# Four indirect transfers in flight, counted on four semaphores

## The edit

Before, the scatters of one half count on one semaphore and wait for nothing between them; the gathers count in batches of four, and a batch's semaphore comes round after 16 gathers. After, both use four semaphores in turn. An indirect transfer waits until the transfer four before it has landed, VectorE waits for each gathered tile by its own count, and the slot loads of a half wait for all four of the scatters' semaphores.

```diff
-def scatter(g, m, slots_d, rows8, xn2, slots_filled):
+FLOW = 4
+def scatter(pool, g, m, slots_d, rows8, xn2, slots_filled):
     for i in range(m * S, (m + 1) * S):
         for k in range(8):
+            n = i * 8 + k
+            if n >= FLOW:
+                pool.wait_ge(slots_filled[n % FLOW], 16 * (n // FLOW))
             at_k = bass.IndirectOffsetOnAxis(ap=rows8[:, i * 8 + k:i * 8 + k + 1], axis=0)
             g.indirect_dma_start(out=slots_d[m // 2][:, :], out_offset=at_k, in_=xn2[:, i, :], in_offset=None)\
-                .then_inc(slots_filled[m // 2], 16)
+                .then_inc(slots_filled[n % FLOW], 16)
...
             def load(s):
                 if s % GROUPS == 0:
-                    sp.wait_ge(slots_filled[s // GROUPS], 16 * HT * 8)
+                    for n in range(FLOW):
+                        sp.wait_ge(slots_filled[n], 16 * HT * 8 // FLOW * (s // GROUPS + 1))
...
                 if m >= BACK:
                     pool.wait_ge(added, m - BACK + 1 + S)
-                if m >= RUN and m % BATCH == 0:
-                    pool.wait_ge(back_in[m % RUN // BATCH], 16 * BATCH * (m // RUN))
+                if m >= FLOW:
+                    pool.wait_ge(back_in[m % FLOW], 16 * (m // FLOW))
...
-                                             in_offset=at_k).then_inc(back_in[m % RUN // BATCH], 16)
+                                             in_offset=at_k).then_inc(back_in[m % FLOW], 16)
...
-            def add_back(q, half, c, waits=True):
+            def add_back(q, half, c):
                 i, k = c % S, 7 - c // S
                 m = q * PAIRS + half * RUN + c
                 dve.wait_ge(added, m + 1)
-                if waits and c % BATCH == 0:
-                    dve.wait_ge(back_in[c // BATCH], 16 * BATCH * (2 * q + half + 1))
+                dve.wait_ge(back_in[c % FLOW], q * (16 * PAIRS // FLOW) + half * (16 * RUN // FLOW) + 16 * (c // FLOW + 1))
```

More of the change, by code:

```diff
@@ L132, in build @@
         groups_due = keep("groups_due", [1, NCHUNK, 8], U32)
-        w_loaded, slots_filled = sem("w_loaded"), [sem(f"slots_filled{h}") for h in range(HALVES)]
+        w_loaded, slots_filled = sem("w_loaded"), [sem(f"slots_filled{n}") for n in range(FLOW)]
         bank = [whole.enter_context(nc.psum_tensor(f"bank{n}", [P, 512], F32)) for n in range(8)]
@@ L332, in attention @@
                              "sh_added"))
-        RING, X_RING, BACK, BATCH = 4, 8, 32, 4
+        RING, X_RING, BACK = 4, 8, 32
         LAST = HALVES * GROUPS
@@ L351, in attention @@
         y_out = [sem(f"slot_y_out{n}") for n in range(RING)]
-        back_in = [sem(f"back_in{n}") for n in range(RUN // BATCH)]
+        back_in = [sem(f"back_in{n}") for n in range(FLOW)]
         slot_xT_ps, slot_xT_ready, up_ps, gate_ready, hid_ready, hidT_ps, hidT_ready, down_ps, slot_y_ready = (
@@ L984, in slots_out @@
                 pool.wait_ge(rows_ready, m + 1)
-                scatter(g, m, slots_d, rows8, xn2, slots_filled)
+                scatter(pool, g, m, slots_d, rows8, xn2, slots_filled)
             def bias(f):
```

## What the kernel has to compute

```python
def _mlp(x, gw, uw, dw):
    return _silu(x @ gw.T) * (x @ uw.T) @ dw.T

x = x + attention(_layernorm(x))
h = _layernorm(x).reshape(T, H)                                   # T = 2048, H = 128
rw = _route(h, gate_w, gate_bias)                                 # (T, 64): 8 weights a row, the rest 0
expert_out = jax.vmap(lambda g, u, d: _mlp(h, g, u, d))(Wg, Wu, Wd)   # 64 experts, 88 wide
routed = jnp.einsum('eth,te->th', expert_out, rw)
x = x + routed + _mlp(h, Sg, Su, Sd)                              # and a shared expert, 176 wide
```

## The kernel as it stood

| what | before |
|---|---|
| median of 3 runs | 537.95 us (536.75 to 540.57) |
| the profiled execution, its time | 540.51 us |
| its span in the trace | 538.7 us |
| mean granted TensorE clock | 0.849 of full speed |
| TensorE matmul busy | 428.9 us (80%) |
| VectorE busy | 362.7 us (67%) |
| GpSimd busy | 302.0 us (56%) |
| of it the 128 scatters (L98) | 128.3 us |
| of it the 128 gathers (L426) | 127.8 us |
| DMA queue of GpSimd, share of 16 engines | 19.0% |

### Its profile

The page is one execution under the profiler, slowest core; times in us unless marked ns, Lnnn a source line. Parts: engine busy times, 40 slices in busy tenths (PEclk is TensorE's granted clock), DMA queues, the critical chain, the costliest instruction groups (busy, mean ns, idle before and its releaser), DMA issues.

```text
span 538.7 us, 12133 instructions
## 1 busy us (share of the span) xinstructions
PE 428.9 (80%) x3688; PEld 350.0 (65%) x3689; DVE 362.7 (67%) x1008; ACT 267.4 (50%) x483; POOL 302.0 (56%) x364
## 2 busy tenths in 40 slices
PE   5493699799988895868314779999999999999930
PEld 2242655594666454757114769999999999997520
DVE  6968036686689687975951864888766666666742
ACT  5873146457645744023204457777666656563200
POOL 8850211023100057777777777777777774777874
PEclk9797559959986798566757899999999999999975
DMA  7289926958790129156998247667677776754142
GB/s 197 56 331 261 280 67 233 168 127 308 219 102 2 40 62 245 58 117 145 296 268 285 94 166 230 228 219 224 222 231 227 229 228 209 222 183 154 46 109 57
DMA packets 107996, 96.20 MB, mean 179 GB/s; under 512 B 34482, under 2 KB 82866, under 8 KB 107954
## 3 DMA queue, kind: packets, MB, share of 16 engines
q1 hardware_dynamic: 94290, 61.95, 43.3%
q0 software_dynamic: 12800, 33.57, 19.0%
q10 hardware_dynamic: 864, 0.14, 0.2%
HBM read 44.25 MB, written 51.38 MB: 178 GB/s over the span
## 4 chain that ended last, share of the span: by engine, by line
PE 48%; DVE 23%; DMA 10%; SPq 9%; ACT 5%; issue 4%; POOL 0%; ACTq 0%; DVEq 0%
PE bank L645 14%; PE bank L665 10%; PE bank L626 5%; PE bank L656 5%; PE bank L1757 4%; SPq L759 4%; DMA kbd<-k_strips 3%; DMA vbd<-slot_rows,rows 2%; DVE wall L1111 2%; DVE x L542 2%; SPq L790 2%; PE bank L1737 1%; PE bank L1741 1%; SPq L798 1%; PE bank L1742 1%
## 5 line engine op out<-in xcount | busy, mean ns | idle before, releaser
L98 POOL DMA_INDIRECT slot_rows<-xn,rows x128 | 128.3, 1002 | 86.7 <-DVE rows L1291 47.9
L426 POOL DMA_INDIRECT vbd<-slot_rows,rows x128 | 127.8, 999 | 45.3 <-issue 28.9
L645 PE MATMUL bank<-wall,amp 128*128 x512 | 88.9, 317 | 7.5 <-DVE sh_hid L511 4.2
L645 PEld LDWEIGHTS bank<-wall,amp 128*128 128x128 f32 x512 | 77.7, 193 | 8.8 <-issue 8.6
L665 PE MATMUL bank<-wall,amp 88*128 x512 | 67.7, 275 | 0.5 <-DVE qs L517 0.5
L511 DVE TENSOR_TENSOR sh_hid<-ex,bank 128x176 f32<-128x176 f32 x128 | 42.1, 336 | 35.7 <-ACT ex L446 28.6
L931 POOL DMA_DIRECT2D slot_rows<-pos x32 | 17.2, 546 | 83.9 <-ACT wall L1534 53.1
L665 PEld LDWEIGHTS bank<-wall,amp 88*128 88x128 f32 x512 | 62.3, 192 | 1.3 <-issue 1.2
L437 ACT ACTIVATE amp<-bank 128x512 f32<-128x512 f32 x64 | 38.1, 596 | 38.1 <-PE bank L626 38.1
L1757 PE MATMUL bank<-qs,kbd 128*32 128x16 f32 x1024 | 47.9, 250 | 11.4 <-DMA kbd<-k_strips 9.6
L1757 PEld LDWEIGHTS bank<-qs,kbd 128*32 128x32 f32 x1024 | 47.2, 208 | 14.4 <-DMA kbd<-k_strips 10.6
(11 more groups left out here) (273 smaller groups left out, 714.2 us busy)
## 6 DMA issues: line engine op xcount, KB each, us to landing
slot_rows<-pos POOLq DMA_DIRECT2D x32, 512.0 KB, 6.0
kbd<-slot_rows SPq DMA_DIRECT2D x64, 256.0 KB, 3.6
slot_rows<-qs SPq DMA_DIRECT2D x64, 256.0 KB
wall<-in_wpack SPq DMA_DIRECT2D x22, 256.0 KB
q_strips<-wall SPq DMA_DIRECT2D x16, 256.0 KB, 3.4
qs<-q_strips SPq DMA_DIRECT2D x16, 256.0 KB
k_strips<-wall SPq DMA_DIRECT2D x8, 256.0 KB
kbd<-k_strips SPq DMA_DIRECT2D x16, 128.0 KB, 6.5
```

Of the source, the lines that this page charges most:

```text
L98: g.indirect_dma_start(out=slots_d[m // 2][:, :], out_offset=at_k, in_=xn2[:, i, :], in_offset=None)\
L426: nc.gpsimd.indirect_dma_start(out=back[:, m % BACK, :], out_offset=None, in_=slots_d[q // 2][:, :], in_offset=at_k).then_inc(back_in[m % ...
L645: ins = t.matmul(bank[bk + n // 2][:, n % 2 * 2 * NI:(n % 2 + 1) * 2 * NI], slot_xT[:, r4 % 2, n * P:(n + 1) * P], up_cols[:, :, bass.ds(a ...
```

## Measured

New time over old: 1.013, so slower.

| what | before | after |
|---|---|---|
| median of 10 runs | 538.22 us (536.75 to 541.78) | 546.09 us (543.67 to 549.03) |
| ratio to before | 1 | 1.013 (95% interval 1.0096 to 1.0164) |
| the profiled execution, its time and span | 540.51, 538.7 us | 543.59, 541.9 us |
| TensorE matmul busy | 428.9 us | 428.0 us |
| the 128 scatters, the 128 gathers, busy | 128.3, 127.8 us | 129.4, 126.4 us |

The change is slower by 1.3% by the ratio, about 7 us (the two medians lie 7.9 us apart). The profiled execution of after took 543.59 us, less than any of the ten runs of its median, so its trace shows less of the loss than they have. Its first scatter also starts 2.5 us earlier (190.78 against 193.25), in work that the change does not touch, so the last five rows count from the first scatter.

A forecast was written before the change was run, and what follows sets the result against it. GpSimd's indirect transfers were taken to pace two stretches, scatters before the first slot load and gathers at the end. 538 us less 0.8 for earlier adds, with a little throttling, gave 537.5 us, range 533 to 549.

The forecast's parts named there:

- 3 to 5 us to land, and no throttle: Scatters ahead of the first slot load: estimated landing 3 to 5 us under load, below four issues' 5.1 us, so none held.
- one bound on a landing under load, 6.1 us: 64th scatter starts at 275.92, slot loads are issued at 281.98, so its landing took at most 6.1 us.
- 0.3 us for throttling: Term in the sum for a little throttling of GpSimd's transfers in the loaded stretches: 0.3 us.
- The limit for four under way, 5.1 us: Each GpSimd transfer: the wait bites only if landing takes longer than four issues, about 4 x 1.27 = 5.1 us.
- Four issues at the end are longer than a landing: Last gathers: the wait does not bite, since the last gather's adds start 2.6 us after it, against 5.1 us.
- The added wait hides in the 0.30 us: Before each GpSimd issue: one more wait should fit in the usual 0.30 us gap, seen with one to three waits.
- About 0.8 us won at the end: After the last landing: three of four adds, 1.14 us together, run earlier, so the end comes about 0.8 us sooner.
- If loaded scatters land after 6 us, 64 of them cost 15 us, and TensorE's stage starts later: First 64 scatters: 1.5 us issue period, later slot load, TensorE and gathers, about 550 us; slower by over 1%: 0.32.
- the chain that ends last: Last stretch, after TensorE has finished: the gathers pace the end, 952 ns each at the median with 0.30 us before each.

## Review

### Why the prediction was wrong

The forecast was 537.5 us, a little faster than before; the change made the kernel 1.3% slower.

**Main cause.** With at most four indirect transfers under way, GpSimd's scatters were held by landings, and GpSimd's own line, 128 scatters and then 128 gathers, is what the end hangs on. In the trace after, six of the eight landings that can be read took 5.06 to 8.13 us from the start of the issue, at a DMA share of 0.93 to 1.04, while four issues take 5.1 us; 18 scatters waited for a landing, 9.1 us beyond their usual idle time. The first gather started 10.8 us later after the first scatter than before. The old kernel's slack, 6.3 us in two waits of GpSimd, before its 65th and 69th gather, for groups of rows that TensorE's stage was not yet done with, took up more than half of that. Pauses of 3.8 us among the gathers came on top, most of them where GpSimd's sequencer, which goes through the instructions ahead of the engine, no longer ran far enough ahead to hide its register loads. The gathers themselves were busy for 1.4 us less, and so the last one came 6.9 us later. Less 1.2 us that were won behind it, this is 5.7 of the 7 us; the profiled execution was shorter than any that the median is taken from, and the rest is not in its trace. The evidence for the cause is that eight transfers under way, with every wait in place, gave 0.9984 of the time before, and four gave 1.013.

**"3 to 5 us to land, and no throttle": the step that failed.** The prediction had one bound on a landing under load, 6.1 us, from the 64th scatter; it took 3 to 5 us for all and left 0.3 us for throttling in its sum. The limit for four under way, 5.1 us, was worked out rightly; the bound lay on the wrong side of it and should have left the question open. It also came from one place: after the change the 64th scatter landed in 2.92 us, as soon as the prediction thought, while others took up to 8.13. The stretches in question were full in the trace before too: DMA share 0.83 from 207 to 220 us and 0.89 from 240 to 282. From 220 to 240 us it was 0.34, and in the like stretch after the change, 214 to 245 us, no scatter was held beyond the usual 0.30 us. The Trainium skill, page "DMA: Bandwidth & Descriptors", section "Anatomy of one DMA — SWDGE (gpsimd) path", gives about 2.0 us plus bytes at 436 GB/s for a transfer issued by GpSimd; for 64 KB that is an estimate of 2.15 us. The quiet landing here agrees roughly, with 2.24 us for a scatter at a DMA share of 0.42; the six loaded ones took two to four times that. The same page, section "Queues, rings and completion order", says that a DMA engine takes turns between the queues that have work, a packet at a time. Long landings beside SyncE's loads fit that, but no run here took those loads away, so contention as the reason for the long landings is not shown.

**"Four issues at the end are longer than a landing": right for the last gathers.** The last one landed after 2.6 us before and 2.7 us after the change. But a limit that holds no transfer still holds the sequencer. Before, it had passed the waits and loaded the registers for the 97th gather 15.3 us ahead; with four under way it was 3.5 us ahead, and the load of 2.7 us showed as a pause, as did those ahead of the 33rd and the 65th gather. With eight it was 8.0 us ahead and these pauses were gone. A fourth pause, 1.44 us before the 114th gather, also comes only with four, and what the sequencer did there is not seen in the trace. All four make 3.8 us beyond the usual 0.30, which were not foreseen. The price was measured: eight gathers under way beside four scatters gave 1.0046, four of each 1.013.

**"The added wait hides in the 0.30 us": right.** With eight under way and all the waits the time was that of before.

**"About 0.8 us won at the end": right, and small.** From the last gather's start to the end it took 5.09 us in place of 6.27, 1.2 us less. When only the gathers and their adds were changed, this was given back among the gathers: the last one came 2.5 us later after the first scatter, and the time was 0.9999 of before.

**"If loaded scatters land after 6 us, 64 of them cost 15 us, and TensorE's stage starts later": the right mechanism on the wrong path.** The first 64 scatters took 7.1 us longer, not 15. TensorE's stage started only 1.7 us later after the first scatter: before, the loads of the scattered rows had stood behind SyncE's weight loads, so after the change they were issued only 4.0 us later, and TensorE started 3.0 us behind their issue in place of 5.2. The loss went through GpSimd to the gathers instead: when the old kernel was made to stop six times in the second half of its scatters until all of them had landed, which left the start of TensorE's stage where it was, it was 1.73% slower. The prediction called the gathers the chain that ends last and did not ask how far back GpSimd had been free of waits. That slack of 6.3 us decided how much of the 10.8 was paid. The forecast's range reached 549 us because of this case; the sum itself had no term for it.

**What adds up, and what does not.** Changing the scatters alone gave 1.0062, changing the gathers and their adds alone 0.9999, both together 1.013: 3.7 us more than the two parts, with an uncertainty of some 3 us. Slack explains a part of this: with the scatters late, the pauses of 1.9 us ahead of the 69th gather are paid, where the old slack lay behind them and could take them up. A direct trial, the gathers' waits put on the old kernel with the six stops, gave 1.0196 (1.0134 to 1.0258) where the stops alone gave 1.0173, too wide to tell. So that the two losses add through lost slack is in part argued.

### What to carry to other kernels

A limit on transfers under way is free only while a landing is shorter than that many issues, and the landing to use is the longest in the fullest stretch: look at the DMA share of each stretch, and leave the depth open where the trace bounds the landing above the limit. An engine that issues a long line of transfers has a slack that can be read off: the idle time before each issue beyond the usual one, from the delay to the end. In this kernel what a delay exceeded it by was paid, and so, once it was used up, were small pauses on that line that it would have taken up. A wait on a recent transfer in front of each issue also takes away the lead in which the sequencer does its own work: four transfers back it showed here, eight back it did not.

### What the runs showed of the hardware

- Of eight indirect scatters of 128 rows, 64 KB, whose landing the trace after shows, the quickest landed 2.24 us after its issue began and the slowest 8.13 us, within one execution and 26 us of each other. With the scatters alone changed it was 2.23 to 7.34 us.
- At the 97th gather GpSimd's sequencer ran 15.3 us, some twelve gathers, ahead of its engine; with waits four back it ran 3.5 us ahead, with waits eight back 8.0.
- GpSimd's pace with nothing to wait for was 0.97 us for a scatter at the median and 0.30 us ahead of it; one more wait in front of an issue did not lengthen it.
- One full drain of the indirect scatters cost 1.6 to 4.6 us of idle time, among slot loads and stores.
